# A later start for batch 1 and a mask inside the reduction, in an attention and mixture-of-experts layer

**Trace summary.** The page is one execution under the profiler, slowest core; times in us unless marked ns, Lnnn a source line. Parts: engine busy times, 40 slices in busy tenths (PEclk is TensorE's granted clock), DMA queues, the critical chain, the costliest instruction groups (busy, mean ns, idle before and its releaser), DMA issues. The chain is left out here.

```text
span 526.5 us, 8736 instructions
## 1 busy us (share of the span) xinstructions
PE 434.8 (83%) x3072; PEld 251.1 (48%) x3090; DVE 320.8 (61%) x797; ACT 270.2 (51%) x600; POOL 115.4 (22%) x187
## 2 busy tenths in 40 slices
PE   3596199999999999999999988497968888698930
PEld 3271044353444444344343423353757777587820
DVE  4758098777778787777778600688823334343607
ACT  2451024666667676666766686237225444454523
POOL 5325001010000100000000000000166666566420
PEclk9975559999999999999999999888999999989975
DMA  4225313021030200202000091010011111112034
GB/s 130 78 71 155 105 54 70 25 59 34 1 87 8 67 26 24 70 1 71 23 2 3 1 291 31 1 60 21 6 46 40 46 42 42 45 37 46 31 113 148
DMA packets 26022, 29.09 MB, mean 55 GB/s; under 512 B 4872, under 2 KB 19441, under 8 KB 25841
## 3 DMA queue, kind: packets, MB, share of 16 engines
q1 hardware_dynamic: 22792, 22.79, 15.1%
q0 software_dynamic: 2496, 5.12, 3.4%
q10 hardware_dynamic: 690, 0.62, 0.5%
HBM read 20.44 MB, written 7.80 MB: 54 GB/s over the span
## 5 line engine op out<-in xcount | busy, mean ns | idle before, releaser
L818 DVE TENSOR_REDUCE mxp<-mx 128x1 f32<-128x512 f32 (+3 forms) x304 | 185.1, 657 | 59.6 <-PE mx L1134 31.0
L618 ACT ACTIVATE pr<-sc 128x512 f32<-128x512 f32 (+1 forms) x304 | 162.2, 576 | 115.3 <-PE sc L1167 79.6
L1162 PE MATMUL sc<-S 75*128 75x512 bf16 (+3 forms) x384 | 112.4, 332 | 15.3 <-DMA S<-negT 14.1
L1129 PE MATMUL mx<-S 72*128 72x512 bf16 (+3 forms) x384 | 117.0, 347 | 2.9 <-DVE mxp L818 2.3
L1182 PE MATMUL oacc<-pr,vb 128*32 128x512 f32 (+3 forms) x768 | 82.2, 502 | 0.9 <-issue 0.4
L1162 PEld LDWEIGHTS sc<-S 75*128 75x128 bf16 x384 | 34.6, 98 | 93.2 <-ACT pr L618 59.2
L688 ACT ACTIVATE pr<-sc,bcur 128x128 f32<-128x128 f32 x156 | 44.4, 371 | 57.6 <-PE sc L1368 31.5
L521 POOL DMA_INDIRECT pr<-hidden_rows,inv x39 | 38.9, 996 | 90.3 <-DVE inv L980 78.7
L1368 PE MATMUL sc<-S,vb 128*128 128x128 f32 x312 | 44.0, 286 | 11.2 <-issue 9.5
L1129 PEld LDWEIGHTS mx<-S 72*128 72x128 bf16 x384 | 36.6, 101 | 32.1 <-DVE mxp L818 11.5
L496 POOL CAST neg<-negm 128x16 bf16<-128x16 f32 x16 | 3.1, 196 | 213.4 <-DVE negm L826 213.4
(11 more groups left out here) (213 smaller groups left out, 431.9 us busy)
## 6 DMA issues: line engine op xcount, KB each, us to landing
S<-q_parts SPq DMA_DIRECT2D x144, 32.0 KB
S<-k_parts SPq DMA_DIRECT2D x21, 192.0 KB
S<-in_we SPq DMA_DIRECT2D x1, 2048.0 KB, 8.5
S<-in_we SPq DMA_DIRECT2D x4, 512.0 KB, 9.5
parts<-token_results SPq DMA_DIRECT2D x4, 512.0 KB, 5.4
x_sb<-in_x SPq DMA_DIRECT2D x2, 512.0 KB, 5.8
hidden_rows<-parts SPq DMA_DIRECT2D x1, 1024.0 KB, 3.9
out_y<-attn SPq DMA_DIRECT2D x4, 256.0 KB, 2.3
```

What stands on the lines that cost most here:

```text
L618: act.activation(pr[:, group % NBUF, h:h + n, at:at + w], src, ACT.Exp, scale=float(DK) ** -0.5).then_inc(s["exp_done"], 1)
L818: dve.tensor_reduce(mxp[:, c, place, h:h + n, i - 4 * c], mx[:, a % RING, 0:n * w].rearrange("p (h n) -> p h n", h=n), AX_X, ALU.max).then ...
L1129: ins = pe.matmul(dst[:, w * m:w * m + w], S3[0:CROSS, r3, 1, q:q + P], S3[0:CROSS, r3, 0, kk:kk + w], start=(m == 0), stop=True, skip_gro ...
L1162: ins = pe.matmul(dst[:, w * m:w * m + w], S3[0:CROSS + 3, r3, 0, kk:kk + P], S3[0:CROSS + 3, r3, 1, q:q + w], start=(m == 0), stop=True, ...
```

**Starting point.**

| What | Value |
|---|---|
| TensorE busy over the span | 434.8 us (83%) |
| VectorE busy | 320.8 us (61%) |
| ScalarE busy | 270.2 us (51%) |
| GpSimd busy | 115.4 us (22%) |
| TensorE, 26 to 40 us | busy 12.87 of 14 us |
| TensorE, 55 to 70 us | busy 5.87 of 15 us, granted clock 0.50 |
| TensorE, 70 to 75 us | busy 5.00 of 5 us, granted clock 0.50 |
| TensorE, 80 to 85 us | granted clock 1.00 |
| VectorE, 70 to 75 us | busy 4.72 of 5 us |
| TensorE, 320 to 330 us (last attention units) | busy 7.92 of 10 us |
| VectorE L764, PSUM minus SBUF into SBUF, 128x512 f32 | 0.69 us each |
| VectorE L804, SCALAR_TENSOR_TENSOR, 128x512 f32 | 0.69 us |

**Task.**

```python
mod = (silu(c) @ wmod).reshape(2, 6, 1, 128)
sa, ca, ga, sb, cb, gb = (mod[:, j] for j in range(6))   # ga and gb: magnitude at least 0.25, sign kept
h = layernorm(x) * (1 + ca) + sa
# attention: 16 heads of 8 channels, latent of 32
Q = (h @ W_dq) @ W_uq;  K = (h @ W_dkv) @ W_uk;  V = (h @ W_dkv) @ W_uv
scores = Q K^T / sqrt(8), causal;  x = x + ga * (softmax(scores) V @ W_o)
h = layernorm(x) * (1 + cb) + sb
# shared expert, and the 2 best of 8 experts per token by a small router
x = x + gb * (shared(h) + sum_e w_e * expert_e(h))
```

**Patch.**

- x is loaded in four pieces, and the modulation weights in two. Only batch 0 is normalised, projected and split in the prologue. Batch 1's normalisation runs on ScalarE, its transposes sit between max units of task 0, and its four Q and K projections and two V projections between max units of task 1, through the same PSUM ring as the max units. The rest of the modulation and the gates sit in task 2. VectorE copies each of these out of PSUM.
- The causal mask of the max units is no longer a matmul that adds `later`. Where a unit holds diagonal blocks, VectorE runs one tensor_tensor_reduce per head, which adds the mask and takes the maximum; its other units stay tensor_reduce.
- Q's parts are stored three times in DRAM, so that a half task's Q is loaded with 4 DMAs instead of 9 and a task needs 11 loads instead of 21.
- SyncE sends the first rows of negated maxima ahead of task 1's loads. Batch 1's parts are stored after task 2's first rows. SyncE, not ScalarE, writes the rows of ones.
- Max units run 20 ahead instead of 18, and catch up over 10 scores instead of 11.

```diff
-AHEAD = 18
-CATCH_UP = 11
+AHEAD = 20
+CATCH_UP = 10
+BETWEEN = {(0, 7): ("xturn", 2, 0), (0, 10): ("xturn", 3, 0),
+           (1, 2): ("proj", 4, 0), (1, 9): ("proj", 5, 0), (1, 16): ("proj", 6, 0), (1, 23): ("proj", 7, 0),
+           (1, 27): ("val", 2, 0), (1, 31): ("val", 3, 0), (2, 3): ("mod", 0, 0), (2, 9): ("gates", 0, 0)}
+HI_AT, RES_AT, MID_AT, LOW_AT = 2, 3, 6, 7
...
-    NLOAD = 21
+    NLOAD = 11
...
             def load_q(t, c, sem):
 
                 r3, _, _ = place_of(t)
-                src = qd[t].rearrange("h d a n -> d a h n")
-                for a in range(3):
-                    for b3 in range(3):
-                        sp.dma_start(S3[24 * a + b3:24 * a + 24:3, r3, 1, QW * c:QW * c + QW].rearrange(
-                            "r (h n) -> r h n", h=HQ), src[:, a, :, HALF * c:HALF * c + HALF]).then_inc(sem, 16)
+                for h in range(HQ):
+                    q = QW * c + HALF * h
+                    row = HQ * DK * t + DK * h
+                    sp.dma_start(S3[0:CROSS, r3, 1, q:q + HALF],
+                                 qd[:, :, row:row + DK, HALF * c:HALF * c + HALF].rearrange("a b d n -> (a b) d n")
+                                 ).then_inc(sem, 16)
...
             store_parts(0)
+            neg_rows(0, 0)
             load(1)
-            neg_rows(0, 0)
-            store_parts(1)
             neg_rows(0, 1)
             load(2)
             for t in range(1, T):
                 for c in range(2):
                     neg_rows(t, c)
+                    if t == 2 and c == 0:
+                        store_parts(1)
...
+            def raw_out(n, a):
+
+                dve.wait_ge(s["aux_ready"], a + 1)
+                dve.tensor_copy(raw[n % 4], mx[:, a % RING, :]).then_inc(s["aux_free"], 1)
...
             def max_unit(t, k, a):
 
-                c, i, h, n, _, w, _, place = MAXU[k]
+                c, i, h, n, _, w, diagonal, place = MAXU[k]
                 dve.wait_ge(s["aux_ready"], a + 1)
-                dve.tensor_reduce(mxp[:, c, place, h:h + n, i - 4 * c], mx[:, a % RING, 0:n * w].rearrange(
-                    "p (h n) -> p h n", h=n), AX_X, ALU.max).then_inc(s["aux_free"], 1)
+                if diagonal:
+
+                    d = DIAGONAL.index((t, k))
+                    if d >= 2:
+                        dve.wait_ge(s["aux_free"], PLACE["max", *DIAGONAL[d - 2]] + 1)
+                    for m in range(n):
+                        ins = dve.tensor_tensor_reduce(
+                            masked[:, d % 2, w * m:w * m + w], mx[:, a % RING, w * m:w * m + w], later[:, HALF - w:HALF],
+                            1.0, LOWEST, ALU.add, ALU.max, mxp[:, c, place, h + m, i - 4 * c:i - 4 * c + 1])
+                else:
+                    ins = dve.tensor_reduce(mxp[:, c, place, h:h + n, i - 4 * c], mx[:, a % RING, 0:n * w].rearrange(
+                        "p (h n) -> p h n", h=n), AX_X, ALU.max)
+                ins.then_inc(s["aux_free"], 1)
...
             x_turn(0)
+            pe.wait_ge(s["wqkv_ready"], 1)
+            project(0)
+            project(1)
             x_turn(1)
-            pe.wait_ge(s["wqkv_ready"], 1)
-            for n in range(4):
-                project(n)
-            x_turn(2)
-            x_turn(3)
-            project_v(0)
-            project_v(1)
-            project(4)
-            project(5)
-            gates()
-            project(6)
-            project(7)
-            project_v(2)
-            project_v(3)
+            project(2)
+            project(3)
+            values_to(aux[:, 0, :], 0).then_inc(s["v_ready"], 1)
+            pe.wait_ge(s["mod_done"], 1)
+            values_to(aux[:, 1, :], 1).then_inc(s["v_ready"], 1)
+            def project_late(n, a):
+                pe.wait_ge(s["hT_ready"], 4)
+                pe.wait_ge(s["aux_free"], a - RING + 1)
+                project_to(mx[:, a % RING, :], n).then_inc(s["aux_ready"], 1)
...
-                if diagonal:
-
-                    ins = pe.matmul(dst[:, 0:n * w].rearrange("p (h n) -> p h n", h=n)[:, :, w - P:w], identb[:, :],
-                                    later[:, 0:n, :], start=False, stop=True, skip_group_check=True)
                 ins.then_inc(s["aux_ready"], 1)
```

More of the change, by code:

```diff
@@ L101, in next_max @@
             order.append(("max", t, k))
+            if (t, k) in BETWEEN:
+                order.append(BETWEEN[t, k])
             if k in LAST_MAX:
@@ L137, in adaln_layer @@
     ORDER = attention_order(T)
-    AUX = [x for x in ORDER if x[0] in ("max", "turn", "out")]
+    AUX = [x for x in ORDER if x[0] not in ("score", "weigh", "xturn")]
     PLACE = {x: a for a, x in enumerate(AUX)}
+    DIAGONAL = [(t, k) for t in range(T) for k in range(NM) if MAXU[k][6]]
     RING = 3
-    NLOAD = 21
+    NLOAD = 11
     STEPS = 4
@@ L214, in adaln_layer @@
         xn = attn
-        ones3 = pr[0:3, NBUF - 1, :, :].rearrange("p h n -> p (h n)").bitcast(BF16)
+        raw = [attn[:, 4 * k:4 * k + 4, :].rearrange("p n c -> p (n c)") for k in (2, 3)] + [
+            hT[:, HALF * k:HALF * k + HALF] for k in range(2)]
+        gsgn, gabs = (raw[k].rearrange("p (k b c) -> p k b c", k=2, b=B) for k in range(2))
+        ones3 = pr[0:3, NBUF - 1, 0, 0:HALF // 2].bitcast(BF16)
         aT = hT[:, 0:1024].rearrange("p (a n) -> p a n", a=2)
@@ L304, in adaln_layer @@
         s = {n: sem(n) for n in names}
-        x_in = [s["x_in0"], s["x_in1"]]
+        x_in = [s[f"x_in{k}"] for k in range(4)]
         parts_out = [s["parts_out0"], s["parts_out1"]]
@@ L333, in store_first @@
+            for g in range(1, 4):
+                load_x(g)
+            sp.dma_start(wo_sb[:, :], wo).then_inc(s["wo_in"], 16)
+            sp.wait_ge(s["ones_ready"], 1)
+            for r3 in range(3):
+                sp.dma_start(S3[CROSS:CROSS + 3, r3, 0, :].rearrange("r (m n) -> r m n", n=HALF),
+                             ones3.unsqueeze(1).broadcast_to([3, HQ * S // HALF, HALF])).then_inc(s["ones_out"], 16)
             def store_first(half):
                 cols = slice(HALF * half, HALF * half + HALF)
-                for kq, dst in ((0, kd), (1, qd)):
+                for kq in range(2):
@@ L342, in store_parts @@
             def store_parts(b):
                 own = 0 if b else HQ * DK
-                for kq, dst in ((0, kd), (1, qd)):
+                rows_of = slice(P * b + own, P * b + P)
+                for kq in range(2):
                     for part in range(3):
                         sp.wait_ge((s["hi_ready"], s["mid_ready"], s["lo_ready"])[part], done(b, kq, 1))
-                        sp.dma_start(dst.rearrange("t h d a n -> (t h d) a n")[P * b + own:P * b + P, part, :],
-                                     parts[own:P, kq, part, b * S:(b + 1) * S]).then_inc(parts_out[b], 16)
+                        src = parts[own:P, kq, part, b * S:(b + 1) * S]
+                        if kq:
+                            sp.dma_start(qd[part, :, rows_of, :].rearrange("b r n -> r b n"),
+                                         src.unsqueeze(1).broadcast_to([P - own, 3, S])).then_inc(parts_out[b], 16)
+                        else:
+                            sp.dma_start(kd.rearrange("t h a d n -> (t h) a d n")[
+                                rows_of.start // DK:rows_of.stop // DK, part, :, :], src).then_inc(parts_out[b], 16)
@@ L457, in _, with low, residue @@
             chained(pool.memset(ones3[:, :].bitcast(F32), ONES2))
-            pool.sem_inc(s["pad_ready"], 1)
+            pool.sem_inc(s["ones_ready"], 1)
+            pool.wait_ge(s["const_ready"], 5)
+            def low(n, r):
+                b, kq, half = QK[n]
+                cols = slice(b * S + 512 * half, b * S + 512 * half + 512)
+                pool.wait_ge(s["mid_ready"], n + 1)
+                pool.tensor_tensor(parts[:, kq, 2, cols], r, parts[:, kq, 1, cols],
+                                   ALU.subtract).then_inc(s["lo_ready"], 1)
+                pool.wait_ge(s["lo_ready"], n + 1)
+            def residue(n):
+                b, kq, half = QK[n]
+                cols = slice(b * S + 512 * half, b * S + 512 * half + 512)
+                pool.wait_ge(s["aux_free"], PLACE["proj", n, 0] + 1)
+                pool.wait_ge(s["hi_ready"], n + 1)
+                pool.tensor_tensor(raw[n % 4], raw[n % 4], parts[:, kq, 0, cols],
+                                   ALU.subtract).then_inc(s["r1b_ready"], 1)
+            for n in range(4):
+                low(n, r1[:, n % 2, :])
             chained(pool.memset(vb[:, :, :, :, :], 0.0))
             chained(pool.memset(vb[:, :, :, :, DK:DK + 1], 1.0))
[L462 to L471, removed]
             chained(pool.memset(wgt[:, :, NE:NE + 1], 1.0))
@@ L510, in values @@
                                  src.rearrange("p j (h d) -> p j h d", h=HQ)).then_inc(s["vb_ready"], 1)
[L512 to L515, removed]
+            split = []
+            for kind, t, k in ORDER:
+                if kind == "max" and k == 0:
+                    values(t)
```

(128 more changed lines are left out.)

150 lines of the change are left out of this document (80 added, 70 removed).

**Outcome.** Faster: a run takes 4.4% less time than it did.

The changed kernel took 507.41 us (median of 10 runs, 504.88 to 509.12) against 530.46 us for the kernel before (median of 10, 527.85 to 533.05). The ratio is 0.9562, 95% interval 0.9534 to 0.9589. The profiled execution took 507.03 us, its span is 505.3 us against 526.5, the mean granted clock 0.922 in both.

What follows compares the result with a forecast made beforehand. The start bounds the kernel until 64.1 us, then TensorE, busy 39.71 of 40 us. Start 21 + mask 14 - moved work 8 - stalls 3 = 24 us off the profiled 528.2, about 505 us, 80% range 496 to 515.

Steps and rivals of the forecast that it cites:

- The start: Prologue up to the first score: first max unit near 28 us, first score near 43 us, 21 us earlier.
- The mask: Max units' masking matmuls on TensorE: 0.06 us each, 32 blocks a task, so 8 tasks save about 14 us.
- VectorE's price: One fused pass per head on VectorE adds some 1.5 us a task to about 25 us.
- the way for the forecast to fail: Fused pass needs twice the time per column: VectorE limits at about 38 us a task, near 555 us; slower 0.04.
- The moved work: Batch 1's prologue work returns inside TensorE's full stream: about 8 us, plus 3 us of stalls in tasks 1 and 2.
- The half clock: Half clock up to 80 us may give back a little; none counted, as VectorE was nearly full there.

**Why the prediction was right.**

The forecast was 505 us (496 to 515), and the kernel took 507.4 against 530.5 us, a ratio of 0.9562.

- **The main cause.** The gain has two main sources. One is the place of the first rows of maxima in SyncE's queue. Before, TensorE stood still for 14.09 us ahead of the first score, because the DMA of those rows was issued behind eighteen loads that take 12.56 us to issue. Sending the rows of maxima ahead of those loads in the kernel before, and nothing else, brought the first score from 64.13 to 49.32 us and the time to 0.9774 of before. Undoing it in the changed kernel brought back a wait of 13.77 us and a ratio of 0.9868. The other source is the mask: with the masking matmul put back on TensorE, the changed kernel rises from 0.9562 to 0.9765 of before. These two, 3.1% and 2.0% when undone one by one, add up to more than the 4.4% of the whole, so they don't simply add. The fewer loads and the lead of 20 units were never run by themselves, and what they are worth is open.
- **The start, forecast as 21 us sooner.** The forecast put the first max unit near 28 us and the first score near 43; they came at 26.48 and 43.10, and the wait for the rows fell from 14.09 to 2.36 us. The reasoning was the right one: once the rows no longer stand behind the loads, they follow the maxima themselves. Of the 21.0 us the order alone gave 14.8 on the kernel before.
- **The mask, forecast as 14 us.** This term was too large. The price of a matmul was read rightly, 0.06 us for 128 columns from start to start (with it, 8 tasks of 32 blocks come to 15 us and not to the 14 of the sum): a steady task fell from 31.98 to 30.34 us, 0.05 us a block. But eight tasks don't all pay. The changed kernel and the same with the mask back on TensorE run level until the maxima of task 2's first half are done (105.53 and 105.35 us), and only from there do they part, by 8.9 us at the last maxima in the traces. Up to there the work that TensorE was spared turned into waits, 2.4 us less busy and 2.4 us more idle between the first score and task 2, and its clock rose 3 us later with the mask on VectorE, which holds back about 1.7 us of work by an estimate. So five to six tasks' worth was gained. The Trainium skill, page "TensorE: Matmul & The Clock Gate", section "Back-to-back issue gap", gives columns over 2.4 GHz plus 2.5 ns for the gap of a matmul by itself, which is 55.8 ns for 128 columns, and about 81 ns a matmul in a stream with weight loads. The trace's 0.06 us agrees with the first and not with the second.
- **VectorE's price, forecast as 1.5 us a task.** It rose by 0.82 us, from 24.77 to 25.59. The fused pass takes 686 ns for 512 columns and 287 for 128, the rate of the plain reduction, so the way for the forecast to fail, a pass at half the rate, didn't come about. Passes that follow each other overlap (one of 0.29 us starts 0.22 us after the last), which the forecast left out.
- **The moved work, forecast as 8 us and 3 us of stalls.** TensorE was idle for 4.2 us between the first score and task 2 in the changed kernel, 2.4 of them in place of masking matmuls. Taking 21.0 us at the start and 8.9 for the mask, a gain of 22.3 at the end of attention leaves, as a remainder, 7.6 us for moved work and stalls together, where the forecast had 11. The term for the mask was 5.1 us too large and these two 3.4, and they cancelled but for 1.7 us; that the sum came so close is in part luck. The price of 8 us was read from 26 to 37.65 us of the kernel before, and up to about 31.8 us that stretch ran at a granted clock of 0.50, while most of the moved work came after 61 us, at 1.00. How much of the 3.4 us this explains wasn't measured.
- **Batch 1's later start is nearly neutral.** With all of the change but this and the lead of 20 units, the kernel took 0.9632 of before, against 0.9562, and the intervals overlap. It bought 6.9 us at the first score, and 1.8 us of that were left at task 2. Even these hang on the clock: the kernel with batch 1 in the prologue ran at half clock up to 64.2 us and again from about 67.7 to 84.7, the changed one had full clock from 61.2 us. From the first score on that is 31 us against 18 at half clock, or about 6.6 us of work, an estimate and more than the 3.7 us that the changed kernel is ahead. Whether the move is worth anything with the clock alike wasn't tried.
- **The half clock, of which nothing was counted.** Between these two kernels that was right: the full clock came 15 us behind the first score before, and 18 us behind it after. But it isn't a small matter. The mask on VectorE alone, on the kernel before, gave 5 us and not the 12 that the tasks' period promises, mostly because the clock then stayed at half until 99.7 us instead of 79.6: with eight f32 matmuls more, which brought the rise to 80 us, the ratio went from 0.9912 to 0.9814.

**What to carry to other kernels.**

In a DMA queue with a fixed order, look at what a small transfer on the critical path stands behind: the time to issue the transfers ahead of it, and whatever these wait for themselves, is a wait like any other, and one moved line can be worth more than a rebuilt prologue. Work moved out of a prologue into a stage where TensorE is full costs its price there (here the first max unit came 11.2 us sooner, and about 7.6 us of it came back as work and stalls), so count both ends. And when less work on TensorE gains less than its price, compare the granted clock window by window before blaming another engine.

**What the runs showed of the hardware that was not expected.**

In the kernel with the mask alone on VectorE, TensorE's granted clock stayed at 0.50 (1.2 GHz) from 64 us until 99.7, while TensorE was recorded as busy 15.88 of 16 us and then 19.78 of 20. In the kernel before it rose at 79.6 us after a stretch of f32 V products; in the one with the mask alone, the same four products (x8 in the timeline) from 76.56 us were followed by no rise, and the next ones of that width, from 96.86 us, were. Eight matmuls more brought the rise to 80 us and the time down from a ratio of 0.9912 to 0.9814. So adding TensorE work made the kernel faster. What separates a stretch that is followed by a rise from one that is not is left open.

The Trainium skill, page "TensorE: Matmul & The Clock Gate", "Part 1: The HAM clock gate", says that for modelling "the ramp penalty is <1% of a typical kernel span" and that it differs from run to run. Here 20 us more at half clock cost about 7 us, 1.3% of the span: the kernel with the eight matmuls more reached task 2 4.5 us sooner (117.91 against 122.40), although its f32 stretch was 2.2 us longer (4.04 against 1.86 us) and its first score 0.7 us later. These are figures of one trace for each kernel; the mean granted clocks of all ten and all four runs (0.889 to 0.909, and 0.916 to 0.921) go the same way.

The same short waits were followed by a fall in one kernel and by none in another. In the kernel with all but the move of batch 1 and the longer lead, the granted clock had been at 1.00 since 64.2 us, TensorE waited 0.25 and 0.38 us for VectorE between 65 and 67 us, and the clock fell at about 67.7 us and came back only at 84.7, with TensorE busy 16.78 of these 17 us. In the kernel with the eight matmuls more, waits of 0.25 and 0.38 us stand at 82.83 and 83.44 us, some 3 us behind the rise, and the clock stayed at 1.00.
